# First cross-attention of a two-layer decoder: values held stationary, transposed probabilities moving, in two column tiles

## What was changed

The values become the stationary operand (122 x 64) and the transposed probabilities (122 x 112) move. Two heads are computed together, one in the output partitions 0 to 63 and one in 64 to 127, with their matmuls alternating; so the output already has the layout of `c0_oT`, and the transposes of the product, `c0_o` and ScalarE's copies of them are gone. The tokens now lie along the free dimension, so the reciprocals are brought into that layout: 8 small matmuls for each half of the heads, a reciprocal column broadcast to 64 columns as the stationary operand and the identity moving; ScalarE copies the result to `c0_B`, and VectorE multiplies by it. The reciprocal comes one step before the product. The values are multiplied at every odd step for two heads, and `c0_PT` has four buffers instead of two. The rest of the diff, left out here, declares SBUF for `c0_B` and renames two semaphores.

```diff
@@ -227,9 +228,10 @@
 
         c0_V0, c0_V1 = t(KR, KCH, INNER // 2), [t(KR, KCH, INNER // 2) for _ in two]
         c0_P = [t(L, KEYS) for _ in two]
-        c0_PT = [t(KR, KCH * L) for _ in two]
+        c0_PT = [t(KR, KCH * L) for _ in range(4)]
         c0_neg, c0_sum, c0_inv = [t(L, H) for _ in two], [t(L, H) for _ in two], t(L, H)
-        c0_o, c0_oT = t(L, INNER), t(128, H // 2, L)
+        c0_oT = t(128, H // 2, L)
+        c0_B = carver(c0_spread, C0_SPLIT_AT - KC * INNER)(128, H // 4 * L)
         c0_gain = t(128, 1)
 
 
@@ -288,12 +290,12 @@
         C0_ITEMS_AT = [[0], [1, 2], [3], [4], [5], ["out"], [6], [7], [8, 9], [10], [11], [12, 13], [14], [15], [16], [17]]
         C0_OUT_SEQ = sum(C0_ITEMS_AT, []).index("out")
 
-        C0_NORMALIZE, C0_OUT_T, C0_RESIDUAL = 2, 3, 6
+        C0_NORMALIZE, C0_SPREAD, C0_RESIDUAL = 2, 1, 6
         C0_T_AT = {}
         for step, items in enumerate(C0_ITEMS_AT):
             for late, p in enumerate(items):
                 if p in range(QK_HALVES):
-                    C0_T_AT.setdefault(max(step + 3 + late, C0_OUT_T + 1), []).append(p)
+                    C0_T_AT.setdefault(max(step + 3 + late, C0_SPREAD + 3), []).append(p)
         C0_STATS_AT = {0: "stats", 2: "normalize", 5: "latents", 14: "high"}
         C0_CONTEXT_T, C0_MASK = 13, 8
 
@@ -1032,22 +1034,25 @@
                     v.tensor_scalar(c0_latn, c0_lat, c0_mv[0:L, CT + 1, 0:1], c0_rs[0:L, CT + 1:CT + 2],
                                     ALU.subtract, ALU.mult).then_inc(sems["c0_xn_ready"][s], 1)
 
-            def cross0_normalize(s, n, half):
+            def cross0_inverse(s, n, half):
 
                 hs = slice(8 * half, 8 * half + 8)
                 v.wait_ge(*ready("c0_P_ready", s, n, 8 * half + 8))
                 v.reciprocal(c0_inv[:, hs], c0_sum[s][:, hs]).then_inc(sems["c0_inv_ready"][s], 1)
-                v.wait_ge(*ready("c0_inv_ready", s, n, half + 1))
+
+            def cross0_normalize(s, n, half):
+
+                v.wait_ge(*ready("c0_B_ready", s, n, half + 1))
                 v.wait_ge(*ready("c0_pv", s, n, 8 * half + 8))
-
-                v.wait_ge(*before("c0_oT_psum", s, n))
-                v.tensor_tensor(c0_o[:, half * 512:(half + 1) * 512].rearrange("p (h d) -> p h d", d=DX),
-                                bank[3][0:L, :].rearrange("p (h d) -> p h d", d=DX),
-                                c0_inv[:, hs].unsqueeze(2).broadcast_to([L, 8, DX]), ALU.mult)\
-                    .then_inc(sems["c0_o_ready"][s], 1)
+                v.tensor_tensor(c0_oT[:, 4 * half:4 * half + 4, :].rearrange("p c k -> p (c k)"), bank[3][:, 0:4 * L], c0_B,
+                                ALU.mult).then_inc(sems["c0_o_ready"][s], 1)
 
             def cross0_cycle(now, done, coming, later):
                 for h in range(H):
+                    if done and h == C0_SPREAD:
+                        cross0_inverse(*done, 1)
+                    if now and h == C0_SPREAD + 8:
+                        cross0_inverse(*now, 0)
                     if done and h == C0_NORMALIZE:
                         cross0_normalize(*done, 1)
                     if now and h == C0_NORMALIZE + 8:
@@ -1098,8 +1103,8 @@
                         (s, n), g = (now, h - 1) if h else (done, H - 1)
                         v.wait_ge(*ready("c0_PT_psum", s, n, g + 1))
 
-                        v.wait_ge(*(ready("c0_pv", s, n, g - 1) if g >= 2 else before("c0_pv", s, n, H - 1 + g)))
-                        v.tensor_copy(c0_PT[g % 2], bank[2][0:KR, 0:KCH * L]).then_inc(sems["c0_PT_ready"][s], 1)
+                        v.wait_ge(*(ready("c0_pv", s, n, g - 3) if g >= 4 else before("c0_pv", s, n, H - 3 + g)))
+                        v.tensor_copy(c0_PT[g % 4], bank[2][0:KR, 0:KCH * L]).then_inc(sems["c0_PT_ready"][s], 1)
 
             def cross0():
                 for s in two:
@@ -1525,13 +1530,12 @@
 
                             act.wait_ge(*(freed("c0_pv", s, n) if half else before("c0_pv", s, n, H // 2)))
                             act.copy((c0_V1[s] if half else c0_V0)[:, j, :], src).then_inc(sems["c0_half_kept"][s], 1)
-                    if done and h == C0_OUT_T:
-                        s, n = done
-                        for half in two:
-                            act.wait_ge(*ready("c0_oT_psum", s, n, half + 1))
-                            act.copy(c0_oT[:, 4 * half:4 * half + 4, :],
-                                     bank[6 + half][:, 0:4 * L].rearrange("p (c k) -> p c k", c=4))\
-                                .then_inc(sems["c0_oT_ready"][s], 1)
+                    for batch, at, half in ((done, C0_SPREAD, 1), (now, C0_SPREAD + 8, 0)):
+                        if batch and h == at:
+                            s, n = batch
+                            act.wait_ge(*ready("c0_B_psum", s, n, half + 1))
+                            act.wait_ge(*(ready("c0_o_ready", s, n, 1) if half else before("c0_o_ready", s, n)))
+                            act.copy(c0_B, bank[7][:, 0:4 * L]).then_inc(sems["c0_B_ready"][s], 1)
                     for p in C0_T_AT.get(h, ()) if coming else ():
                         s, n = coming
                         kind, rows, j, half = C0_HALF[p]
@@ -1796,7 +1800,7 @@
             def cross0_output(done, coming):
 
                 s, n = done
-                pe.wait_ge(*ready("c0_oT_ready", s, n))
+                pe.wait_ge(*ready("c0_o_ready", s, n))
                 if coming:
 
                     pe.wait_ge(*ready("c0_half_kept", *coming, C0_OUT_SEQ - 1))
@@ -1823,14 +1827,21 @@
                             cross0_output(done, coming)
                     elif coming:
                         cross0_project(coming, done, first)
-                    if done and h == C0_OUT_T:
-                        s, n = done
-                        for half in two:
-                            pe.wait_ge(*ready("c0_o_ready", s, n, half + 1))
+                    for batch, at, half in ((done, C0_SPREAD, 1), (now, C0_SPREAD + 8, 0)):
+                        if batch and h == at:
+                            s, n = batch
+                            pe.wait_ge(*ready("c0_inv_ready", s, n, half + 1))
+                            if coming:
+
+                                pe.wait_ge(*(ready("c0_xnT_ready", *coming) if half else
+                                             ready("c0_knT_ready", *coming, len([p for at in range(h) for p in C0_T_AT.get(at, ())]))))
                             for c in range(4):
-                                col = (4 * half + c) * 128
-                                ins = transpose(bank[6 + half][:, c * L:(c + 1) * L], c0_o[:, col:col + 128], L)
-                            ins.then_inc(sems["c0_oT_psum"][s], 1)
+                                for odd in two:
+                                    g = 8 * half + 2 * c + odd
+                                    ins = pe.matmul(bank[7][odd * DX:(odd + 1) * DX, c * L:(c + 1) * L],
+                                                    c0_inv[:, g:g + 1].broadcast_to([L, DX]), ident[0:L, 0:L],
+                                                    start=True, stop=True)
+                            ins.then_inc(sems["c0_B_psum"][s], 1)
                     for p in C0_T_AT.get(h, ()) if coming else ():
                         s, n = coming
                         kind, rows, j, half = C0_HALF[p]
@@ -1838,8 +1849,10 @@
 
                         if p >= 2:
                             pe.wait_ge(*ready("c0_knT_ready", s, n, p - 1))
-                        elif done:
-                            pe.wait_ge(*ready("c0_oT_ready", *done, p + 1))
+                        elif done and p == 1:
+                            pe.wait_ge(*ready("c0_B_ready", *done))
+                        if now and p == 7:
+                            pe.wait_ge(*ready("c0_B_ready", *now, 1))
                         for c in range(4):
                             ins = transpose(bank[6 + half][:, c * rows:(c + 1) * rows],
                                             c0_kn[p % 3][0:rows, c * 128:(c + 1) * 128], rows)
@@ -1856,9 +1869,9 @@
                             ins = transpose(bank[2][0:KR, j * L:(j + 1) * L], c0_P[g % 2][:, j * KR:(j + 1) * KR], L)
                         ins.then_inc(sems["c0_PT_psum"][s], 1)
 
-                    if now if h >= 2 else done:
-                        (s, n), g = (now, h - 2) if h >= 2 else (done, H - 2 + h)
-                        pe.wait_ge(*ready("c0_PT_ready", s, n, g + 1))
+                    if h % 2 and (now if h >= 3 else done):
+                        (s, n), g = (now, h - 3) if h >= 3 else (done, H - 2)
+                        pe.wait_ge(*ready("c0_PT_ready", s, n, g + 2))
                         if g == 0:
                             pe.wait_ge(*ready("c0_half_kept", s, n))
 
@@ -1867,10 +1880,13 @@
 
                             pe.wait_ge(*ready("c0_o_ready", s, n, 1))
                         for j in range(KCH):
```

(24 more changed lines are left out.)

## The computation

```python
def _L0_xattn_ref(x, latents, mask, ...):
    ...
    q = (ln @ Wq).reshape(b, m, h, d).transpose(0, 2, 1, 3)
    kv = jnp.concatenate([xn @ Wkv, ln @ Wkv], axis=1)
    kv = kv.reshape(b, n + m, 2, h, d)
    ...
    qn = rmsnorm(q, qn_g) * scale
    kn = rmsnorm(k, kn_g)
    sim = jnp.einsum('bhid,bhjd->bhij', qn, kn)
    ...
    sim = jnp.where(padded_mask[:, None, None, :], sim, max_neg)
    attn = jax.nn.softmax(sim.astype(jnp.float32), axis=-1).astype(sim.dtype)
    out = jnp.einsum('bhij,bhjd->bhid', attn, v)
    out = out.transpose(0, 2, 1, 3).reshape(b, m, h * d)
    return out @ Wout + bout
```

## Where the time went without the edit

| what | value |
|---|---|
| median of 3 runs | 2608.05 us |
| profiled execution, its own time | 2607.52 us |
| its span | 2605.7 us |
| TensorE busy (matmul) | 2251.7 us, 86% |
| VectorE busy | 1367.1 us, 52% |
| ScalarE busy | 1237.0 us, 47% |
| GpSimd busy | 770.6 us, 30% |
| values times probabilities, L1870, matmul | 233.1 us, 2048 instructions |
| transposes of all stages, L1658, matmul | 448.7 us, 3300 instructions |
| window 329 to 1303 us: TensorE, VectorE, ScalarE busy | 959.69, 552.68, 539.65 of 974.00 us |

### One profiled run, no edit

The page is one execution under the profiler, slowest core; times in us unless marked ns, Lnnn a source line. Parts: engine busy times, 40 slices in busy tenths (PEclk is TensorE's granted clock), DMA queues, the critical chain, the costliest instruction groups (busy, mean ns, idle before and its releaser), DMA issues.

```text
span 2605.7 us, 47009 instructions
## 1 busy us (share of the span) xinstructions
PE 2251.7 (86%) x14474; PEld 1606.3 (62%) x14474; DVE 1367.1 (52%) x4369; ACT 1237.0 (47%) x4237; POOL 770.6 (30%) x714
## 2 busy tenths in 40 slices
PE   2886699999999999999942999977776899999898
PEld 1554477777777777777731888855554445545343
DVE  1665455555555555555551000026665677767576
ACT  1774455555555555555410212225554577776411
POOL 1333755545555544454115000014333000000000
PEclk9998799999999999999955999987777999999899
DMA  8100000000000000000016655510000000000000
GB/s 246 22 0 14 7 8 8 8 8 8 8 7 7 7 7 7 7 7 1 1 35 181 195 182 189 182 39 15 14 14 14 21 19 13 16 18 1 4 12 12
DMA packets 82819, 101.78 MB, mean 39 GB/s; under 512 B 10402, under 2 KB 74500, under 8 KB 82436
## 3 DMA queue, kind: packets, MB, share of 16 engines
q1 hardware_dynamic: 79620, 92.90, 11.8%
q0 software_dynamic: 3072, 7.34, 0.9%
HBM read 80.28 MB, written 19.95 MB: 38 GB/s over the span
## 4 chain that ended last, share of the span: by engine, by line
PE 62%; issue 21%; DVE 7%; ACT 4%; POOL 3%; SPq 1%; DMA 1%; DVEq 0%; POOLq 0%; ACTq 0%
PE bank L1792 15%; PE bank L1658 10%; PE bank L1870 7%; PE bank L1934 6%; PE bank L1947 6%; PE bank L1818 5%; PE bank L2084 4%; PE bank L1748 3%; ACT arena L1447 3%; PE bank L1671 2%; PE bank L1804 2%; POOL sorted_rows L783 1%; PE bank L1727 1%; PE bank L1692 1%; SPq L489 1%
## 5 line engine op out<-in xcount | busy, mean ns | idle before, releaser
L1658 PE MATMUL bank<-ident,arena 112*122 112x112 f32 (+5 forms) x3300 | 448.7, 272 | 222.9 <-DMA arena<-sorted_rows 54.1
L1658 PEld LDWEIGHTS bank<-ident,arena 112*122 112x122 f32 (+5 forms) x3300 | 374.9, 143 | 372.2 <-issue 163.5
L1506 ACT ACTIVATE arena<-arena 112x488 f32<-112x488 f32 x256 | 180.8, 706 | 308.4 <-DVE arena L1064 308.4
L1599 ACT ACTIVATE arena<-bank,arena 125x112 f32<-125x112 f32 x768 | 264.6, 392 | 121.6 <-DVE arena L1307 120.7
L726 POOL TENSOR_TENSOR arena<-arena,power 122x8 f32<-122x8 f32 (+1 forms) x160 | 268.7, 1680 | 155.0 <-DVE arena L1085 153.3
L1792 PE MATMUL bank<-c_rounded 128*122 128x512 f32 x768 | 291.1, 409 | 0.0
L1102 DVE COPY arena<-bank 122x448 f32<-122x448 f32 x256 | 160.2, 626 | 233.5 <-PE bank L1658 232.8
L1064 DVE CUSTOM_DVE_ANT_0 arena<-bank,arena 112x488 f32<-112x488 f32 x256 | 169.7, 663 | 173.6 <-PE bank L1818 173.6
L1447 ACT ACTIVATE arena<-arena 112x112 f32<-112x112 f32 x512 | 192.5, 380 | 100.9 <-DVE arena L861 100.9
L1870 PE MATMUL bank<-arena 122*112 122x64 f32 x2048 | 233.1, 257 | 0.0
L1870 PEld LDWEIGHTS bank<-arena 122*112 122x112 f32 x2048 | 221.3, 178 | 0.1
(11 more groups left out here) (215 smaller groups left out, 4014.8 us busy)
## 6 DMA issues: line engine op xcount, KB each, us to landing
arena<-in_L_ffn_w SPq DMA_DIRECT2D x42, 1024.0 KB, 5.7
arena<-in_ctx SPq DMA_DIRECT2D x32, 375.0 KB
sorted_rows<-relbias SPq DMA_DIRECT2D x1, 5376.0 KB, 26.7
arena<-sorted_rows SPq DMA_DIRECT2D x21, 256.0 KB, 5.2
expert_rows<-arena SPq DMA_DIRECT2D x21, 256.0 KB, 5.7
weights<-in_L_xattn_Wkv SPq DMA_DIRECT2D x1, 2048.0 KB, 9.5
weights<-in_L_ffn_We SPq DMA_DIRECT2D x2, 1024.0 KB
X<-in_x SPq DMA_DIRECT2D x1, 1792.0 KB, 11.1
```

The source lines that it names most:

```text
L1506: act.activation(c0_P[h % 2], c0_P[h % 2], ACT.Exp, bias=c0_neg[s][:, h:h + 1], scale=-1.0, accum_out=c0_sum[s][:, h:h + 1]).then_inc(sems ...
L1599: ins = act.activation(c1_P[c][:, j, g * L:(g + 1) * L], bank[u % 4][0:CTR, g * L:(g + 1) * L], ACT.Exp, bias=c1_neg[:, c, at:at + 1], acc ...
L1658: return pe.transpose(dst, src, ident[0:rows, 0:rows])
```

## Forecast, written ahead of the run

TensorE, nearly always busy, was taken to bound the first cross-attention: 4.0 us a batch gained, a 2.4 us delay with 2.65 us given back behind it, net 0.25 us, 4 us in all: 2604 us, range 2582 to 2630.

## Timing with the edit

Run time went up by 1.2%.

The changed kernel takes 2638.56 us (median of 4 runs, 2637.41 to 2639.29) against 2606.39 us for the kernel before in the same session. The ratio is 1.0122, with a 95% interval of 1.0104 to 1.0139. The time lies outside the range that was forecast.

What follows compares the result with a forecast made beforehand.

Steps and rivals of the forecast that it cites:

- the mechanism of the matmuls holds: First cross-attention, TensorE: column tiles overlap, about 55 ns an instruction; a pair of heads takes 0.88 us instead of 1.50.
- the rest: First cross-attention, TensorE, beside values and spread: the eight transposes replaced by the spread matmuls take 0.8 us.
- VectorE's chain eats the gain at the start of a batch: First cross-attention, batch start: a longer chain makes TensorE wait for VectorE's copy until about 1093.3, a 2.4 us delay.
- the 2.65 us given back behind the wait: First cross-attention, after TensorE's wait for VectorE's copy: the faster matmuls give back about 2.65 us a batch.
- What the forecast called the cause: Batch start: VectorE's product waits for ScalarE's reciprocal copy behind two projected items; work behind it some 2.3 us later.
- a wait costs its length: First cross-attention: TensorE's longer wait entered the sum as a 2.4 us delay, with no term for the clock.
- the program is the sum of its work: First cross-attention: 0.25 us net a batch, 4 us in all, from work and waits, with no term for code length.
- The forecast's worst case: First cross-attention: VectorE's late start also delays later heads by 1.5 us a batch, about 2628 us; slower had 0.30.

## Review

### Why the prediction was wrong

**The main cause.** The change makes TensorE's own work cheaper: in batches without slow clock it falls from 62.6 to 59.4 us, 3.2 us a batch. This is lost in the same batch. In the fourth step TensorE waits for VectorE's copy of the transposed probabilities, now 3.0 us instead of 0.5 us, with 0.3 us in another wait; and after the wait its clock is granted at half for a while, which costs another 1.6 us. So a batch takes 64.3 us instead of 63.1. The second part is code loading: the loop over two batches grew from 1792 to 1893 instructions on TensorE, and each of its five returns now costs a wait of about 3 us and some slow clock, 4.1 to 4.6 us in all, where the kernel before paid it once. Over 12 batches measured from wait to wait (391.59 to 1185.18 us, against 392.06 to 1154.01 us before) the change cost 31.6 us: about 14 us by the batches and about 17 us by the returns.

**That the mechanism of the matmuls holds: right.** The forecast had 55 ns an instruction for 64 stationary columns in two column tiles, from four tiles of 32 columns elsewhere in the kernel; 58 ns were measured. It had 5.0 us less a batch for the values and 1.8 us more for the spread; 4.8 and 1.8 us were measured. The net gain on TensorE was forecast as 4.0 us and was 3.2 us. The term that was too large is the rest: the transposes fell by 0.6 and not 0.8 us, and the projections became 0.4 us dearer (26.7 to 27.2 us a batch at full clock).

**That VectorE's chain eats the gain at the start of a batch: right in kind, too large in size.** The forecast had the wait in the fourth step end 2.4 us later than before, counted from the start of the batch; it ends 1.9 us later (16.1 us instead of 14.2 us after the batch's first scores). TensorE's own work ahead of that point got 0.9 us shorter, where the forecast's sum implies 1.35 us (4.0 less the 2.65 us given back behind the wait). So the idle time a batch rose by 2.8 us and not by the 3.75 us (2.4 + 1.35) that the sum holds. What the forecast called the cause, ScalarE's copy of the spread reciprocals behind two projected items, is only a part: with that copy moved ahead of them the wait fell from 3.0 to 2.0 us, and the kernel took 2611.39 us. With the token normalization of a later batch taken out of VectorE's chain instead, the wait fell to 0.8 us in the loop, the stage from 1008.8 to 960.5 us, and the kernel took 2570.39 us.

**That a wait costs its length: wrong, and the first step that failed.** The sum took the wait at its own length and put the clock at nothing. The stage had 61 us at half clock against 3 us before, 1.6 us a batch; the four score instructions behind one wait took 1.97 us instead of 1.08 us, and the one batch whose wait had no slow stretch behind it took 62.7 us instead of 64.3 us. The Trainium skill, "TensorE: Matmul & The Clock Gate", section "HAM oscillation — how this bites in real kernels", tells of a kernel that waits in every tile and falls to the slower clock in every tile; this trace agrees, with a slow stretch behind nearly every wait of 3.0 us. With that wait at 2.0 us the slow stretches came to 38 us.

**That the program is the sum of its work: wrong, and the second step that failed.** Nothing in the forecast spoke of the length of the code, although the change adds instructions and the kernel before has one wait of 2.95 us, without any releaser, at 570.42 us, where the loop first returns. One hundred instructions without work in the loop of the kernel before (1892 in all) brought the wait to all five returns and made the kernel slower by 0.7%; the changed kernel with only one of the eight spread matmuls of each half computed (1781 instructions) had it at none. The instruction queue's packets go the same way: 97 in the two long loops, 60 and 51 in the short ones. Between 680 and 1200 us the changed kernel moved 35 of them and the kernel before none. The Trainium skill, "Runtime: NRT & Kernel Launch", section "Instruction fetch mechanics", says that a taken branch to a target outside the current window of two pages forces a fetch before execution goes on. The waits of 2.9 to 3.4 us at the returns agree with the fetch, but not with a window of two pages of 256 instructions: the loop of 1781 instructions returned without a wait. The section also gives TensorE's store as 2048 instructions; the loops that waited here at every return had 1892 and 1893, so the measured lengths are the safer guide.

**The sum and the range.** The forecast had, in effect, 4.0 us gained on TensorE and 3.75 us lost in waits, a net gain of 0.25 us a batch. Measured were 3.2 us gained, 2.8 us lost in waits and 1.6 us in the slow clock, a net loss of 1.2 us in the typical batch, with the returns on top. Without slow clock and code loading the sum would have stood close (3.2 - 2.8 = 0.4 us), in part by luck, as both terms were too large and their errors cancel. The forecast's worst case, a further delay of later heads on VectorE by 1.5 us a batch, didn't occur: no further wait for VectorE shows after the fourth step. The time was near that case (2628 us) for two other reasons.

### What to carry to other kernels

Shortening the busiest engine's work pays only up to the next engine's chain in the same step; where that engine already waits half a microsecond, find what stands in the chain (here a normalization for a later batch, 2.2 us, ahead of a copy that is needed now) and move it first. With it moved, the same change made the stage 13.3 us faster than the kernel before with the same move. Count a wait of some microseconds on TensorE at more than its length (here 1.6 us more for one of 3.0 us), and count instructions in a long unrolled loop as a cost: look in the trace for idle time at the loop's start that has no releaser, and in the instruction queue for packets.

### What the runs showed of the hardware

**A loop near the limit waits now and then.** The kernel before, with 1792 instructions in the loop, waited at one of five returns, and with the normalization moved (still 1792) at two, with 69 packets on the instruction queue. At 1781 there was none, at 1892 and 1893 five. The instruction queue shows the same from its side: at 1792 it fell silent after about two passes (no packet between 680 and 1200 us), at 1781 after the first (none between 550 and 1200 us), at 1893 never. Whether the position of the loop in memory plays a part wasn't tried.

**A later part can take 20 us less with the same code.** From the last score of the cross-attention to the end of the span it is 1308.4 us in the kernel before and 1308.5 us in the changed one, but 1287.2 us in the changed kernel with the moved normalization and 1287.8 us in the profiled execution of the kernel with the padded loop. The code there is the same. With the long time this part has 302 us at half clock, with the short time 220 us (a mean granted clock of 0.88 and of 0.91). The second self-attention lies in it and has many short waits. The median duration of one of its matmuls shows it; the kernel before, and the changed kernel with the moved normalization:

```profile
L1727 PE MATMUL bank<-arena x1024: 257/283/397, 68.6 to 2008.0; 112*32 112x112 f32 x171
```

```profile
L1731 PE MATMUL bank<-arena x1024: 257/259/397, 67.4 to 1968.8; 112*32 112x112 f32 x171
```

The spans of the two profiled executions differ by 39.4 us (2605.7 and 2566.3): 17.9 us come from the stage that was changed and 21.2 us (1308.4 - 1287.2) from what follows it. The changed kernel with the moved normalization had a mean clock of 0.937 to 0.943 in all its four runs. Of the padded kernel, of the changed one with the earlier copy and of the kernel before with the moved normalization, one run in five, five and ten lay 17 to 19 us below its median, at a higher mean clock than the others. So of the 32 us by which the changed kernel with the moved normalization beats the kernel before (2570.39 against 2602.61 us), 21 us lie in a part whose code is the same. Why is open; a comparison by stages isn't touched by it.
